# Sparse propagation: sorted groups of 1536 edges, three to a period, beside six direct groups

### What does this kernel compute?

```python
def spmm(h):
    return segment_sum(adj_val[:, None] * h[adj_col], adj_row, num_segments=N)
h = acc = E
for _ in range(2):                       # LAYERS
    h = l2norm(spmm(h))
    acc = acc + h
graph_item_embs = acc / 3
hidden = graph_item_embs[items]
seq_hidden = take_along_axis(hidden, alias_inputs[..., None], axis=1)
mask = (inputs != 0)[..., None]
hs = sum(seq_hidden * mask, 1) / sum(mask, 1)
nh = tanh(concat([flip(pos_emb), seq_hidden]) @ w1)
nh = sigmoid(nh @ glu1_w.T + glu1_b + (hs @ glu2_w.T)[:, None, :])
sess_emb = sum((nh @ w2 * mask) * seq_hidden, 1)
scores = 12 * l2norm(sess_emb) @ l2norm(graph_item_embs).T
```

### What was edited?

A period becomes 6 direct groups of 1024 edges and 3 sorted groups of 1536 (12 to a partition); 18 periods, 6 direct groups ahead of them (ALONE) and a short group of 320 edges make a layer, so 114 direct groups and the short one stand where 135 and one stood: 916 gathers a layer instead of 1084. Each sorted group has its own window of 128 rows, and its column blocks have 128 columns and 32 lanes; four blocks make a chunk, 25 chunks a group, 75 a period, in 21 units of 3 or 4. A chunk needs four row matmuls instead of eight, and its selection is 128 wide instead of 288. A rank of 32 or more in a block, or a group over 128 rows wide, raises the flag. The sort's rank comes from a matmul over all 12 places and from comparing pairs within a partition; its wide operations cover the three groups at once.

```diff
-    DIRECT = 9
-    PART = 4
-    SPAN = DIRECT + PART
-    PERIODS = FULL // SPAN
+    DIRECT = 6
+    PART = 3
+    BQ = 12
+    BE = P * BQ
+    SPAN = DIRECT * GE + PART * BE
+    PERIODS = NNZ // SPAN
+    ALONE = (NNZ - PERIODS * SPAN) // GE
...
-    CB = 2 * P
-    BLK = -(-N // CB)
-    RW = 288
+    TILE = 32
+    LANES = P // TILE
+    BLK = -(-N // P)
+    CH = -(-BLK // LANES)
+    CHUNKS = PART * CH
     CU = 4
-    UNITS = -(-BLK // CU)
+    PU = -(-CH // CU)
+    UNITS = PART * PU
...
                 for c, b in enumerate(chunks(u)):
-                    for h in range(2):
-                        for s in range(0, P, TS):
-                            last = mm(brow_ps[s:s + TS, c * D:(c + 1) * D], oh[:, h, c * P + s:c * P + s + TS],
-                                      gnat_b[:, 2 * b + h, :], start=h == 0, stop=h == 1, tile_position=(0, s))
+                    for j in range(LANES):
+                        at = slice(j * TILE, (j + 1) * TILE)
+                        last = mm(brow_ps[at, c * D:(c + 1) * D], oh[:, c * P + j * TILE:c * P + (j + 1) * TILE],
+                                  gnat_b[:, min(b % CH * LANES + j, BLK - 1), :], start=True, stop=True,
+                                  tile_position=(0, j * TILE))
...
                 for c, b in enumerate(chunks(u)):
-                    last = mm(bsum_ps, brows[:, u % 2, c * D:(c + 1) * D], bsel[:, u % 2, c, :],
-                              start=b == 0, stop=b == BLK - 1)
+                    last = mm(banks[PART_BANK[u // PU]], brows[:, u % 2, c * D:(c + 1) * D], bsel[:, u % 2, c, :],
+                              start=b % CH == 0, stop=b % CH == CH - 1)
...
-                for h in range(2):
-                    nc.scalar.activation(dist[:, h, 0:n], bcol_ps[:, 0:n], ACT.Abs, bias=minus_lane[:, h:h + 1]
-                                         ).then_inc(dist_done, 1)
+                nc.scalar.activation(dist[:, 0:n], bcol_ps[:, 0:n], ACT.Abs, bias=minus_lane).then_inc(dist_done, 1)
...
-                nc.scalar.activation(oh[:, :, 0:n], dist[:, :, 0:n], ACT.Relu, bias=plus_one[:, 0:1], scale=-1.0
+                nc.scalar.activation(oh[:, 0:n], dist[:, 0:n], ACT.Relu, bias=plus_one[:, 0:1], scale=-1.0
                                      ).then_inc(oh_ready, 1)
...
                     for a in range(PART):
-                        mm(order_ps[:, a, :], before, order[:, a * Q + Q - 1, :], start=True, stop=a == 0)
-                        for x in range(a):
-                            last = mm(order_ps[:, a, :], every, order[:, x * Q + Q - 1, :], start=False, stop=x == a - 1)
+                        for r in range(BQ):
+                            last = mm(order_ps[:, a, :], before, block_hot[:, a * BQ + r, :], start=r == 0, stop=r == BQ - 1)
...
-                for r in range(1, Q):
-                    dve.wait_ge(sort_step, sort_at(n, 7 + r))
-                    v.tensor_tensor(run[:, :, r, :], run[:, :, r - 1, :], hot[:, :, r, :], ALU.add).then_inc(sort_step, 1)
-
-            def sort_rank(n):
+            def sort_pairs(n):
+                eb = eblock_i.rearrange("p (a r) -> p a r", r=BQ)
+                v.tensor_tensor(pairs, eb.unsqueeze(3).broadcast_to([P, PART, BQ, BQ]),
+                                eb.unsqueeze(2).broadcast_to([P, PART, BQ, BQ]), ALU.is_equal).then_inc(sort_step, 1)
...
+            def sort_ranks(n):
+                hot = block_hot.rearrange("p (a r) b -> p a r b", r=BQ)
                 dve.wait_ge(order_done, n + 1)
...
+                v.tensor_tensor(hot, hot, order_ps.unsqueeze(2).broadcast_to([P, PART, BQ, BLK]), ALU.mult).then_inc(sort_step, 1)
+                dve.wait_ge(sort_step, sort_at(n, S_CODES + 1))
+                v.tensor_reduce(erank[:, :], block_hot, AX.X, ALU.add).then_inc(sort_step, 1)
...
+                v.tensor_scalar(over_rank, most_rank, float(TILE), None, ALU.is_ge).then_inc(sort_step, 1)
```

More of the change, by code:

```diff
@@ L146, in session_graph_scores @@
         lane = take(1)
-        minus_lane = take(2)
+        minus_lane = take(1)
         plus_one = take(1)
+        nwin_i, nwide_i = (take(NG, 1).bitcast(I32) for _ in range(2))
         take = carve(temps)
@@ L275, in session_graph_scores @@
         sl_idx = sem("sl_idx")
-        sl_landed = [sem(f"sl_landed{k}") for k in range(Q)]
+        sl_landed = sem("sl_landed")
         sl_sel = sem("sl_sel")
@@ L328, in used @@
         def used(layer, j):
-            return layer * (ITERS + (1 if j == 0 else 0))
+            return layer * ((NDIRECT + SETS - j) // SETS)
         def acc_at(layer, a):
@@ L340, in chunks @@
         def chunks(u):
[L342 to L357, removed]
@@ L359, in session_graph_scores, with chunks_done, units_of, direct_group @@
-        S_ORDER, S_RANK, S_CODE, S_ALL = 15, 22, 53, 58
+            first, end = (CH * x // PU for x in (u % PU, u % PU + 1))
+            return range(u // PU * CH + first, u // PU * CH + end)
+        def chunks_done(layer, u):
+            return layer * PERIODS * CHUNKS + u // PU * CH + CH * (u % PU) // PU
+        def units_of(m):
+            return range(UNITS * m // DIRECT, UNITS * (m + 1) // DIRECT)
+        def direct_group(i, m):
+            return i * GP + (ALONE + m if m < DIRECT else ALONE + GP + m - DIRECT)
@@ new lines, in session_graph_scores, with add_place, bank_free @@
+        DIRECT_BANK = (0, 1, 0, 3, 0, 2)
+        PART_BANK = (2, 1, 3)
+        def add_place(layer, i, place, first=False):
+            return i * ADDS + acc_at(layer, ALONE - 2 + place + (first and place == 0))
+        def bank_free(layer, i, m, first):
+            if first and m < 2:
+                return acc_at(layer, ALONE - 1 + m)
+            if m in (0, 1):
+                return add_place(layer, i, (DIRECT_ADD[4], PART_1)[m] - ADDS) + 1
+            return add_place(layer, i, (DIRECT_ADD[0], LAST_PART, DIRECT_ADD[2], PART_0)[m - 2], first) + 1
@@ L452, in table_blocks @@
                              ).then_inc(s, 16)
[L454 to L465, removed]
+            head(adj_col, col, loaded["cols0"])
+            bounds(first_i, 0, loaded["first"])
+            head(adj_row, row_i, loaded["edges0"])
+            head(adj_val, val, loaded["edges0"])
+            for src, dst, k in ((adj_col, col, "cols0"), (adj_row, row_i, "edges0"), (adj_val, val, "edges0")):
+                edges(src, dst, 0, EARLY, loaded[k])
+            bounds(last_i, -1, loaded["last"])
             for x in range(PIECES):
@@ L558, in slow_gathers, with slow_group @@
             def slow_gathers(table):
+                def slow_group(g, c, columns):
+                    windows = pool.value_load(nwin_i[0:1, bass.ds(g, 1)], min_val=0, max_val=NB)
+                    with pool.If(windows > 0):
+                        m = pool.snap(slow_groups, min_val=0, max_val=2 * NG)
+                        pool.wait_ge(sl_group, m + 1)
+                        pool.sem_inc(pool_go, 1)
+                        nc.gpsimd.tensor_copy(idx_flat[:, 0:columns], col[:, bass.ds(c, columns)]).then_inc(sl_idx, 1)
+                        pool.wait_ge(sl_idx, m + 1)
+                        pool.sem_inc(pool_go, 1)
+                        for k in range(BQ):
+                            x = k % columns
+                            gather(gath[:, k, :], table, idx_flat[:, x:x + 1], sl_landed)
+                        pool.reg_add(slow_groups, slow_groups, 1)
@@ L574, in _ @@
-            nc.gpsimd.iota(iota_i, pattern=[[1, RW]], base=0, channel_multiplier=0).then_inc(constants_made, 1)
+                    with pool.Fori(0, ALONE) as g:
+                        slow_group(g, g * Q, Q)
+                    with pool.Fori(0, PERIODS) as n:
+                        for m in range(DIRECT):
+                            slow_group(direct_group(n, m), direct_col(n, m), Q)
+                        for k in range(PART):
+                            slow_group(part_group(n, k), part_col(n, k), BQ)
@@ L582, in _ @@
                     pool.wait_ge(h_stored, 16 * (QUADS + 1))
-                with pool.Fori(0, ITERS) as i:
+                with pool.Fori(0, NDIRECT // SETS) as i:
                     for j in range(SETS):
                         gather_group(table, j, used(layer, j) + i)
-                gather_group(table, 0, used(layer, 0) + ITERS, TP, TQ)
+                for j in range(NDIRECT % SETS):
+                    gather_group(table, j, used(layer, j) + NDIRECT // SETS)
+                gather_group(table, TAIL_SET, used(layer, TAIL_SET) + NDIRECT // SETS, TP, TQ)
                 pool.wait_ge(tables_ready, 1)
@@ L694, in slow_sums, with slow_group @@
                 pe.wait_ge(acc_done, acc_at(layer, NA))
+                def slow_group(g, columns):
+                    windows = pe.value_load(nwin_i[0:1, bass.ds(g, 1)], min_val=0, max_val=NB)
+                    with pe.If(windows > 0):
+                        m = pe.snap(slow_groups, min_val=0, max_val=2 * NG)
```

(89 more changed lines are left out.)

626 lines of the change are left out of this document (310 added, 316 removed).

### What does the profiler show before the change?

The page is one execution under the profiler, slowest core; times in us unless marked ns, Lnnn a source line. Parts: engine busy times, 40 slices in busy tenths (PEclk is TensorE's granted clock), DMA queues, the critical chain, the costliest instruction groups (busy, mean ns, idle before and its releaser), DMA issues.

```text
span 3324.8 us, 96080 instructions
## 1 busy us (share of the span) xinstructions
PE 2724.9 (82%) x35021; PEld 2224.6 (67%) x35022; DVE 1885.9 (57%) x5953; ACT 1416.1 (43%) x2927; POOL 2388.9 (72%) x2376
## 2 busy tenths in 40 slices
PE   4889888889888888985988888898888889925767
PEld 3777767667777667773877777777777777714434
DVE  7566656655666656643556556555566455425444
ACT  2444434434344333441545445444445445423444
POOL 7677777777777777775777777777777777647640
PEclk8999999999999999995999999989899999856778
DMA  9222222222222222224222222222222222259995
GB/s 148 48 53 57 52 53 56 54 54 58 53 53 57 57 51 58 55 56 130 55 64 73 64 73 66 70 63 70 61 73 70 63 72 72 57 72 93 140 152 190
DMA packets 221278, 242.13 MB, mean 73 GB/s; under 512 B 118062, under 2 KB 169352, under 8 KB 220776
## 3 DMA queue, kind: packets, MB, share of 16 engines
q0 software_dynamic: 78976, 168.25, 25.0%
q1 hardware_dynamic: 141800, 67.10, 7.4%
HBM read 190.32 MB, written 44.87 MB: 71 GB/s over the span
## 4 chain that ended last, share of the span: by engine, by line
POOL 62%; issue 22%; PE 9%; DMA 3%; DVE 2%; ACT 1%; POOLq 0%; DVEq 0%; SPq 0%; ACTq 0%
POOL arena L546 59%; POOL gnat L546 3%; PE win L647 2%; PE py L636 2%; DMA gnat<-gm_scratch,cidx 2%; DMA arena<-gm_scratch,cidx 1%; PE win L615 1%; PE pt L680 0%; PE py L820 0%; DMA arena<-h_scratch,idx_ring 0%; PE py L615 0%; DVE arena L1207 0%; ACT temps L948 0%; POOLq L583 0%; PE win L853 0%
## 5 line engine op out<-in xcount | busy, mean ns | idle before, releaser
L546 POOL DMA_INDIRECT arena<-in_L_rec_E,idx_ring x1084 | 1149.1, 1060 | 346.9 <-issue 328.1
L546 POOL DMA_INDIRECT arena<-h_scratch,idx_ring x1084 | 1047.7, 967 | 353.7 <-issue 328.2
L1229 DVE TENSOR_SCALAR stages<-arena,stages 128x288 f32<-128x288 f32 x1470 | 549.2, 435 | 790.3 <-PE win L647 780.5
L647 PE MATMUL win<-stages 128*128 128x288 f32 x2940 | 824.3, 423 | 0.0
L636 PE MATMUL py<-gnat,arena 128*32 128x128 f32 x23520 | 780.8, 288 | 4.0 <-ACT arena L928 4.0
L636 PEld LDWEIGHTS py<-gnat,arena 128*32 128x32 f32 x23520 | 665.0, 116 | 57.6 <-issue 12.7
L1207 DVE TENSOR_SCALAR arena<-arena 128x128 f32<-128x128 f32 x2176 | 592.2, 363 | 175.5 <-issue 113.4
L647 PEld LDWEIGHTS win<-stages 128*128 128x128 f32 x2940 | 532.2, 192 | 196.4 <-issue 71.2
L615 PE MATMUL win<-arena 128*128 128x128 f32 x2896 | 467.2, 311 | 202.6 <-issue 72.8
L615 PEld LDWEIGHTS win<-arena 128*128 128x128 f32 x2896 | 407.9, 216 | 254.6 <-issue 106.2
L914 ACT ACTIVATE arena<-pm,stages 128x512 f16<-128x512 f32 x780 | 474.6, 659 | 131.4 <-PE pm L625 124.3
(11 more groups left out here) (211 smaller groups left out, 1884.8 us busy)
## 6 DMA issues: line engine op xcount, KB each, us to landing
scores<-stages SPq DMA_DIRECT2D x24, 768.0 KB, 22.3
arena<-in_L_rec_E,idx_ring POOLq DMA_INDIRECT x1084
arena<-h_scratch,idx_ring POOLq DMA_INDIRECT x1084
gm_scratch<-temps SPq DMA_DIRECT2D x48, 256.0 KB, 2.5
h_scratch<-temps SPq DMA_DIRECT2D x24, 256.0 KB
small<-in_L_rec_E SPq DMA_DIRECT2D x24, 256.0 KB
scores<-arena SPq DMA_DIRECT2D x8, 768.0 KB, 4.7
arena<-gm_scratch,cidx POOLq DMA_INDIRECT x100, 15.4
```

The costliest lines, as they stand in the source:

```text
L546: nc.gpsimd.indirect_dma_start(dst, None, src, bass.IndirectOffsetOnAxis(ap=index, axis=0)).then_inc(s, 16)
L647: last = mm(bsum_ps, brows[:, u % 2, c * D:(c + 1) * D], bsel[:, u % 2, c, :], start=b == 0, stop=b == BLK - 1)
L1229: v.tensor_scalar(bsel[:, u % 2, c, :], iota, brow[:, at], bval[:, at], ALU.is_equal, ALU.mult).then_inc(bsel_ready, 1)
```

### What were the times without the change?

| | before |
|---|---|
| median of 3 runs | 3306.37 us |
| profiled execution: its own time, its span | 3326.93 us, 3324.8 us |
| PE, DVE, ACT, POOL busy | 2724.9 (82%), 1885.9 (57%), 1416.1 (43%), 2388.9 (72%) us |
| indirect gathers of the two layers | 1084 + 1084 |
| chain that ended last, by engine | POOL 62%, issue 22%, PE 9%, DMA 3% |

### What did the forecast say?

GpSimd's gathers bound the kernel before, TensorE the changed one: layers of 1470 and 1339 us against 1479 and 1374, 44 us less, plus 20 us for loop ends, gave 3240 us, range 3140 to 3350.

### What happened to the run time?

The edit cost 1.6% of the run time.

The changed kernel takes 3360.9 us (median of 4 runs, 3353.7 to 3368.6) where the kernel before took 3306.8 us on the same chip: a ratio of 1.016 (95% interval 1.0115 to 1.0204), 54 us slower. The forecast was 3240 us, range 3140 to 3350.

A forecast was written before the change was run, and what follows sets the result against it.

The forecast's parts named there:

- the gathers' saving of 444 us: Both propagation loops: 168 fewer gathers a layer would save 444 us if GpSimd's pace alone counted.
- a new period costs TensorE 73 and 67 us of work: Both layers' loops: 48 direct columns and 75 cheaper chunks keep TensorE busy 73 and 67 us, GpSimd 66 and 61.
- 94% busy: Both layers' loops: TensorE, as the pace, is 94% busy, so a period takes 78 and 71 us.
- 20 us for shorter loop ends: After each layer's loop: fewer rows remain to be handled, 20 us less in all.
- to hide mostly: VectorE's sort: a wide operation grows from 1568 to 3528 columns, three times a period, expected mostly not to show.
- The rival that was named: Sorted groups: a block overflowing 32 lanes (0.45 expected) forces the slow path, about 3440 us; slower overall had chance 0.24.

### Why the forecast failed

The change trades gathers, GpSimd's work, for sorted chunks, TensorE's work. The forecast had three steps: the gathers' saving of 444 us would not be had, since TensorE becomes the pace; a new period costs TensorE 73 and 67 us of work; and TensorE would be 94% busy, which made periods of 78 and 71 us and, with 20 us for shorter loop ends, a kernel 64 us faster. It came out 54 us slower.

**The main cause of the 54 us: the new periods run at TensorE's pace, 82.2 and 74.8 us in the two layers, of which it works 71.0 and 63.0 and idles 11.2 and 11.8.** That TensorE would become the pace was forecast rightly. With half of all its gathers left out the kernel before fell by 9.5%, from 3324 to 3004 us; the changed kernel with the same cut fell by 1.5%, and its periods did not move (82.2 to 82.1 us and 74.8 to 74.8). With 30 of 75 chunks' row matmuls left out it fell by 6.4%, of which a part is idle time at the loops' ends that went too. The 168 gathers saved in each layer were taken from an engine that then waits for TensorE. In ns per edge, with 13,312 edges in an old period and 10,752 in a new one:

| ns per edge | first layer | second layer |
|---|---|---|
| before, at the gathers' pace | 7.41 | 6.88 |
| before, half the gathers left out | 6.79 | 5.91 |
| after | 7.65 | 6.96 |
| after, half the gathers left out | 7.64 | 6.96 |

The new arrangement is 3% and 1% above the old pace of the gathers, and 13% and 18% above what the old arrangement takes when gathers hardly hold it. Of those 0.85 and 1.05 ns an edge, TensorE's work is 0.59 and 0.27 and its idle time 0.26 and 0.78. The six groups ahead of each layer still run at the gathers' pace, 11.0 and 10.2 us for 1024 edges, where the periods take 7.8 and 7.1.

**The price of TensorE's work was right, a little high**: busy 71.0 and 63.0 us a period where 73 and 67 were forecast. The high one for the second layer came from a busy time that was read while TensorE waited on gathers: the kernel before shows 81.6 us busy a period there, and 74.4 us for the same matmuls with half the gathers, at a granted clock of 0.97 instead of 0.94.

**The step that failed is "at 94% busy a period takes 78 and 71 us".** TensorE is 86.4% and 84.2% busy, so it idles 11.2 and 11.8 us a period where 4.7 and 4.3 were allowed. With the work a little below its price that leaves 4.2 and 3.8 us a period too many, 18 x (4.2 + 3.8) = 144 us. No row stood behind the 94%: TensorE was 85% and 89% busy in the kernel before, and not all of its idle time was a wait on gathers. In the first layer it waited 7.2 us a period for VectorE's sort (200 to 1400 us; who waited for whom: us, times, longest):

```profile
PE pt L670 <- DVE temps L1254: 86.2, 12, 7.3
```

With half the gathers left out that wait was still there (86.3 us, 12 times), and the kernel before idled 10.3 and 4.3 us in periods that hold 24% more edges. So in the first layer the idle time hardly grew, and was there to be read; in the second it grew from 4.3 to 11.8. In the changed kernel 150 of the 163 us that TensorE idles from 200 to 1400 us, 14.6 periods, have these names:

```profile
PE win L702 <- issue: 46.4, 14, 3.6
PE win L735 <- DVE stages L1330: 41.3, 15, 2.8
...
PE py L723 <- ACT arena L1023: 32.0, 58, 1.1
PE pt L764 <- DVE small L1393: 30.6, 15, 3.1
```

These are the end of a turn, the selections, the one-hots, and VectorE's small pieces of the sort, 3.2, 2.8, 2.2 and 2.1 us a period. In the second layer (1700 to 2800 us, 14.7 periods) the first three are 60.9, 58.2 and 29.3 us, 4.1, 4.0 and 2.0 a period. Runs changed three of them:

- The end of a loop's turn, 3.2 to 4.3 us in which TensorE and VectorE both do nothing. In the kernel before, GpSimd's loop ran on beside it, and the time went by the gathers. With two periods in a turn the changed kernel lost 2.2% of its time, and ended below the kernel before (0.994).
- VectorE's selections. With one selection for a unit instead of 3 or 4 it lost 1.8%.
- ScalarE's one-hots, 0.8% when cut to 128 columns.

Measured on other chips than the changed kernel itself, each of these shares is uncertain by some 0.5%. The periods bear out the first (16 x 4.5 = 72 us) and most of the second (18 x 2.7 = 49 us); with short one-hots the first layer's got longer. None of the three removes the idle time; what one run takes away comes back in part as another wait. The rest was not isolated. In the first layer a part of it is the sort's widest operations. The forecast expected them "to hide mostly", and the timeline of the changed kernel shows that they don't (start us, us; idle before and its releaser in brackets):

```profile
357.89 3.83 DVE L1370 TENSOR_TENSOR temps<-temps,pt 128x3528 f16<-128x3528 f16 x1
...
361.75 3.83 DVE L1372 TENSOR_REDUCE erank<-temps 128x36 f32<-128x3528 f16 x1
...
363.05 0.86 PE L723 MATMUL py<-gnat,arena 128*32 128x128 f32 x24
...
365.50 1.62 DVE L1330 TENSOR_SCALAR stages<-arena,stages 128x128 f32<-128x128 f32 x6
366.66 0.50 PEld L735 LDWEIGHTS win<-stages 128*128 128x128 f32 x2 [3.02 <-DVE stages L1330]
366.66 0.58 PE L735 MATMUL win<-stages 128*128 128x128 f32 x1 [2.75 <-DVE stages L1330]
```

Two operations of 3.83 us stand back to back on VectorE, the selections of the next unit come only behind them, and the double buffer of selections covers 5 of those 7.7 us: TensorE idles 2.75 us. At one such gap a period that is about 50 us for the layer, and the wait list above has just 15 waits on selections in 14.6 periods, none above 2.8 us. The small pieces of the sort add 2.1 us a period. No run took these operations away, so this is read from the trace and not shown by a run.

**The 20 us for "fewer rows remain after each loop's end" were too few, as far as the sum shows.** From a layer's first gather to the next stage's first, the two layers take 2940 us before and 2971 us after. The old periods at the gathers' pace are 2853 of the one, the new periods with the six groups ahead 2953 of the other, 100 us more; what is left, the short group and the end of the layer, is 87 and 18 us, 69 less where 20 were forecast. GpSimd's own wait behind its last gather did rise, from 23.7 to 39.9 us and from 46.5 to 61.8, but only because its gathers now end ahead of TensorE's backlog of chunks, which the length of the periods counts already. So the layers came out 144 - 49 = 95 us above the forecast. Most of the rest of the miss of 121 us is the distance of the two profiled executions from their medians (27 us). No run isolates the layers' ends.

The rival that was named, a block with more than 32 edges, did not come about. The other way to a slower kernel, idle times of TensorE that don't shrink with the period, was not named.

### What carries over to other kernels?

Work moved off the engine that sets the pace pays only up to the next engine's pace, and that pace is its work plus its idle time, not its busy share at full use. Fixed idle times, such as a loop's end or the longest operation of an engine that shares an in-order stream with short urgent ones, are hidden while another engine paces the loop and are paid in full once it doesn't; more and smaller periods pay them more often. The cheapest test ahead of such a change is to thin out the work of the present bottleneck: the floor found that way (3004 us here) tells what the second engine leaves, better than its busy time does. The second is to read what that engine waits for besides the bottleneck; 7.2 us a period stood there.

### What did the runs show of the hardware?

- **At the end of a loop's turn TensorE idles 3 to 5 us; that the loading of instructions is behind it is likely and not shown.** The timeline of the changed kernel around one, where the engines' work stops and resumes with none waiting for another's:

```profile
735.97 1.16 PE L735 MATMUL py<-stages 128*128 128x128 f32 x8
736.10 0.59 ACT L1017 COPY stages<-py 128x512 f32<-128x512 f32 x1 [0.53 <-PE py L723]
736.59 0.62 ACT L1023 ACTIVATE arena<-arena,stages 128x384 f32<-128x384 f16 x1
...
739.48 1.11 DVE L1308 TENSOR_SCALAR arena<-arena 128x128 f32<-128x128 f32 x4 [3.68 <-issue]
740.14 0.30 PEld L702 LDWEIGHTS win<-arena 128*128 128x128 f32 x2 [3.21 <-issue]
```

  With 30 chunks' row matmuls left out, TensorE's part of it went away in the first layer: the idle time ahead of the first group was 0.1 us in all over 14 turns, where it had been 43.4 us in 13. In the second it fell from 4.3 to 1.0 us a turn. VectorE's stayed (56.7 us in 14 turns). With it went the traffic of an instruction queue; the page of that run, then of the changed kernel, then of the one with two periods in a turn:

```profile
q8 instruction: 52, 0.85, 0.1%
```

```profile
q8 instruction: 363, 5.95, 0.7%
```

```profile
q8 instruction: 336, 5.51, 0.7%
```

  If the 0.85 MB are what is loaded outside the loops, the changed kernel loads 5.1 MB in 32 turns, 159 KB a turn, for a turn of about 1040 matmuls and as many weight loads in the first layer and 940 in the second; the cut one has about 790 in the first. The volume itself is not what costs: two periods in a turn load nearly as much and idle half as often. The jump back to the start of the turn is the likelier cause. The Trainium skill, "Advanced Engine Details and Errata", section "ISA Cache", gives TensorE an instruction cache of 128 KB, 256 instructions to 16 KB. By that page, as an estimate, 2048 instructions fit. The first layer's turn (2070 matmuls and weight loads) lies above that and the cut one (1580) below, which agrees with their idle times; the second layer's has 1870 and idles all the same, so there it agrees only if the waits, branches and register instructions, which the profile doesn't count, make up the difference. The section "Control Flow Timing" of the same page of the Trainium skill has about 0.05 us for a branch, which the traces' 3 to 5 us don't contradict but show to be the smaller part. That the fetch is the cause was not tested by itself.
- **A gap of 3 us on TensorE costs more than itself, since the granted clock falls behind it.** Up to the end of the turn shown above the granted clock was 1.00; TensorE then sat idle for 3.0 us, and behind it the clock was 0.50, the lower of its two levels (1.2 GHz), from 742 to 743 us, 0.58 from 743 to 745, and 1.00 again from 745 to 750. The 16 matmuls of the first group behind a turn took 2.8 to 3.7 us at 13 of 14 turns of the first layer and 3.4 to 3.8 in the second, where the same 16 take 1.8 to 2.0 us elsewhere. In the chain of the changed kernel:

```profile
328.27 3.20 issue
331.47 3.63 PE win L702 x16
...
356.72 1.79 PE win L702 x16
```

  This goes with a turn that is taken away giving back 4.1 and 4.9 us, more than its idle time. The gap that the sort leaves in the first layer does the same: behind the one at 693.9 us the clock was 0.50 for 6 us. One direct group of a period usually stands there, and its matmuls are half as long again as in the second layer, which has no sort (200 to 1400 us, then 1700 to 2800):

```profile
L702 PE MATMUL py<-arena 128*128 128x128 f32 x240 | 52.7, 408 | 0.5
```

```profile
L702 PE MATMUL py<-arena 128*128 128x128 f32 x240 | 29.2, 275 | 0.0
```

  So a part of TensorE's busy time is a price of its idle time. How much of a period it is was not measured; with a granted clock of 0.94, all of the time that the lower level can cost is 0.06 x 82.2 = 5 us, an estimate from above.
- **Busy time of TensorE is not a fixed price.** The same matmuls of a period in the second layer were 81.6 us busy at the gathers' pace and 74.4 us with half the gathers, at a granted clock of 0.94 and 0.97. The clock's ratio makes 2.5 of the 7.2 us; what makes the rest (the waits between matmuls, or the gathers' traffic, which the run halved too) is open.
- **The granted clock moved with small edits**: 0.94 in the first layer of the changed kernel, 0.90 with fewer row matmuls and 0.91 with short one-hots. Both have more long gaps: TensorE waited for selections 14 times from 200 to 1300 us in the changed kernel (38.6 us), 30 times with fewer row matmuls (71.4 us) and 27 times with short one-hots (53.4 us). With short one-hots the first layer's period rose from 82.2 to 84.3 us though work was taken away, and the second layer's fell from 74.8 to 72.2 at 0.92. That the gaps lowered the clock fits what is seen behind single gaps, and no run tested it.
